# A delta-rule recurrence over 16 chunks, from one chain of states to a forward chain and a backward chain of products that meet at state 12

## The chip, the cores and the metric

The kernel runs on all eight cores of one Trainium2 chip. Every core runs the same program on its own data: two batch rows of 512 positions, and in each row four tiles of 128 positions, so that each core delivers one tile of one row. The time is that of the device in microseconds, of the slowest core. The median of three runs before the change is 226.29 us (226.26 to 226.91).

## The reference, cut to what matters

The network is a decoder of two layers, each with an attention, a cross attention and a feed-forward part of a shared expert and eight more. The change is in the attention of the second layer, a delta-rule recurrence over the positions, for each of four heads (keys of 32, values of 64):

```
def step(S, inp):
    qt, kt, vt, bt = inp
    pred = jnp.einsum('bhk,bhkv->bhv', kt, S)
    vd = bt[..., None] * (vt - pred)
    S = S + kt[..., None] * vd[..., None, :]
    o = jnp.einsum('bhk,bhkv->bhv', qt, S)
    return (S, o)
_, oT = jax.lax.scan(step, S0, (qT, kT, vT, bT))
```

Behind it come an RMS norm of o over the 64 values, a projection, a residual and a layer norm. Then the cross attention of the second layer and its feed-forward part follow, which is the last stage.

## The kernel before, in words

The 512 positions are 16 chunks (NC) of 32 (CH), four to a tile of 128 (CT = 4, HT = 4 tiles). Only the last tile's outputs are wanted, but the state S must be carried through all chunks before it. With the inverse of each chunk's triangular system known, u (the new values) and w (what is taken off by the old state) of each chunk are matrices, and the state obeys S[n+1] = S[n] - M[n] S[n] + K[n]^T u[n] with M[n] = K[n]^T w[n], per head a 32x32 matrix times 32x64.

What this trace touches, in the order of TensorE's queue, after the copies of u and w to SBUF (L718, L719 on ScalarE, L1218, L1219 on VectorE):

- keep_warm (L1326) issues matmuls on a dummy tile that nobody reads. W holds their numbers; W[17] = 8 of 512 columns stand ahead of the wait for the copies.
- L1644 transposes w, L1649 forms the 64 matrices M in fp32 on 32x32 tiles of the array, L1658 (d_new) forms K^T u of a chunk, four matmuls; four chunks' worth stand ahead of the loop. W[18] = 12 warming matmuls of 256 columns follow.
- The loop over n from 1 to 14: wait for state n, four matmuls M[n] S[n] (L1687) into the PSUM place that holds the new product already, four matmuls of the new product three chunks ahead (L1658), from chunk 12 on eight matmuls of the state against w and q (L1669), then W[9] = 3 or W[21] = 2 warming matmuls. VectorE adds the old state (L1231) and tells TensorE.
- L1704 makes the outputs of the last tile. ScalarE squares them (L734), VectorE copies and sums them (L1244, L1247), TensorE transposes (L1710), ScalarE copies (L737), TensorE projects (L1717). GpSimd raises the mean square to the power -1/2 (L418, the helper root), and VectorE scales and adds with it (L1252). VectorE's layer norm follows (up to L848), while W[11] = 20 warming matmuls run; TensorE's transpose L1320 waits for it.

Engines work their queues in order. Two queues beside the chain matter. ScalarE's has, behind the copy of M (L724), the weights of experts 7 and 8 of the last stage: high part (high_f, L521) and scaling (scale_f, L528) of each. GpSimd's has the low parts (L487), for experts 4 to 8, each waiting for its scaling, and only behind all five the power for the output norm (L418):

```
for e in range(BY_DVE_F, NE):

    pool.wait_ge(s("f_scaled"), e - BY_DVE_F + 1)
    nc.gpsimd.tensor_tensor(fw[:, 1, e, :], f_stage[:, e % FSLOTS, :], fw[:, 0, e, :],
                            ALU.subtract).then_inc(s("f_split_pool"), 1)
root(GH, rt[:, 0, 0:GH], rt[:, 2, 0:GH])
```

These GpSimd lines are the same in both kernels. The order of all work is written out by hand; nothing plans it.

## Time and profile before

| what | value |
|---|---|
| median of three runs | 226.29 us |
| the profiled execution | 225.82 us |
| its span, slowest core | 224.0 us |
| spans of the eight cores | 221.2 to 224.0 us |
| TensorE / VectorE / ScalarE / GpSimd busy | 91% / 61% / 56% / 28% |
| recurrence: first copy of M to L1704, core 2 | 163.5 to 178.8 us |

### The profile page before, as it was taken

Reading aid. Unit: us, or ns where it says so; the run is one execution under the profiler, and the core shown is the slowest. Engines: PE = TensorE matmul, PEld = TensorE weight load, DVE = VectorE, ACT = ScalarE, POOL = GpSimd, SP = SyncE. Lnnn points to the kernel's source line nnn. Section 1 sums busy time; section 2 is a strip of 40 time slices with the busy share of each in tenths; the row PEclk is TensorE's granted clock in tenths of the full one; section 3 lists DMA queues with packets and bytes.
Section 4 is the critical chain, followed back from the end, with each engine's and each line's share of the span. In section 5 each row is a group of like instructions: output and inputs, shape, how many; then the busy total and the mean of one; then the engine's idle time right before and its main releaser. Section 6 shows DMA issues by size and latency. Waiting matters only on the chain.

```text
span 224.0 us, 5912 instructions; the slowest of 8 cores (221.2 to 224.0 us)
## 1 busy us (share of the span) xinstructions
PE 203.0 (91%) x2477; PEld 144.3 (64%) x2477; DVE 136.9 (61%) x413; ACT 125.4 (56%) x260; POOL 62.9 (28%) x54
## 2 busy tenths in 40 slices
PE   7899998889599999999999999849979999989982
PEld 3338974757494577777779475729756554847881
DVE  2836977766527495988778996771313252043974
ACT  2027789897331899989897058813180041504560
POOL 7000005999900000000000104029955021010651
PEclk9999999999769999999999999997999999999998
DMA  5999995003670000303030300000000000000000
GB/s 115 260 356 343 237 325 151 3 0 105 194 230 0 0 3 0 110 0 110 0 108 0 105 3 0 4 0 7 3 6 3 3 3 0 0 0 3 0 4 12
DMA packets 6946, 15.72 MB, mean 70 GB/s; under 512 B 1779, under 2 KB 3675, under 8 KB 6824
## 3 DMA queue, kind: packets, MB, share of 16 engines
q1 hardware_dynamic: 6920, 15.35, 22.6%
q8 instruction: 19, 0.31, 0.6%
q14 instruction: 7, 0.06, 0.1%
HBM read 15.28 MB, written 0.07 MB: 68 GB/s over the span
## 4 chain that ended last, share of the span: by engine, by line
PE 60%; DVE 14%; POOL 9%; ACT 8%; issue 4%; DMA 2%; POOLq 0%; SPq 0%; ACTq 0%; DVEq 0%
PE ps L1326 15%; PE ps L1510 8%; PE ps L1523 7%; POOL arena L424 5%; PE ps L1622 4%; POOL cwf L436 3%; DMA arena<-in_x_oth 2%; PE ps L1320 2%; ACT hid L641 2%; ACT arena L646 2%; PE ps L1393 2%; POOL arena L431 2%; PE ps L1465 2%; ACT arena L592 2%; DVE hid L1196 1%
## 5 line engine op out<-in xcount | busy, mean ns | idle before, releaser
L1326 PE MATMUL ps<-warm 128*128 128x512 f16 (+1 forms) x255 | 57.2, 365 | 1.2 <-DVE warm L978 1.2
L1326 PEld LDWEIGHTS ps<-warm 128*128 128x128 f16 x255 | 23.8, 100 | 24.0 <-issue 2.1
L1078 DVE SCALAR_TENSOR_TENSOR arena<-hid,arena 128x512 f16<-128x512 f32 x36 | 23.6, 688 | 8.1 <-ACT arena L646 8.0
L1523 PEld LDWEIGHTS ps<-cwf,arena 128*128 128x128 f16 x432 | 24.8, 98 | 1.9
L1523 PE MATMUL ps<-cwf,arena 128*128 128x128 f16 x432 | 25.4, 219 | 0.0
L641 ACT ACTIVATE hid<-ps,fb 128x512 f32<-128x512 f32 x36 | 23.9, 687 | 2.2 <-PE ps L1510 2.2
L1510 PE MATMUL ps<-arena,cwf 128*128 128x512 f16 x108 | 24.8, 379 | 0.0
L424 POOL TENSOR_TENSOR arena<-arena,sm 128x616 f32<-128x616 f32 x8 | 13.5, 1689 | 31.5 <-DVE sm L1041 31.4
L646 ACT ACTIVATE arena<-hid 128x512 f16<-128x512 f32 x36 | 21.8, 636 | 0.0
L446 POOL MEMSET wx<- 128x512 f32 x1 | 0.5, 524 | 62.9 <-DVE pre L1067 62.9
L1510 PEld LDWEIGHTS ps<-arena,cwf 128*128 128x128 f16 x108 | 10.3, 99 | 11.0
L592 ACT ACTIVATE arena<-ps,sm 128x77 f32<-128x77 f32 x64 | 14.9, 385 | 0.5 <-DVE sm L1036 0.5
L1465 PE MATMUL ps<-arena 128*128 128x128 f32 (+1 forms) x80 | 12.2, 310 | 2.9 <-DVE arena L1032 2.9
L1465 PEld LDWEIGHTS ps<-arena 128*128 128x128 f32 (+1 forms) x80 | 11.4, 222 | 3.7 <-DVE arena L1032 3.4
L487 POOL TENSOR_TENSOR arena<-arena 128x1152 f16<-128x1152 f32 x5 | 11.7, 2366 | 2.6 <-ACT arena L528 2.6
L418 POOL TENSOR_TENSOR rt<-rt,minus_half 128x1 f32<-128x1 f32 (+1 forms) x6 | 3.7, 624 | 29.4 <-DVE rt L819 19.4
L1067 DVE SCALAR_TENSOR_TENSOR pre<-ps,comb,pre 128x128 f32<-128x128 f32 x40 | 11.7, 342 | 0.4 <-PE ps L1790 0.2
L1776 PE MATMUL ps<-hid,arena 128*128 128x128 f16 x162 | 10.5, 219 | 0.9 <-DVE hid L1294 0.9
L1421 PE MATMUL ps<-arena,xT 128*128 128x308 f32 x32 | 10.6, 421 | 0.0
L509 ACT ACTIVATE xT<-ps,cols 128x512 f32<-128x512 f32 x3 | 2.3, 777 | 14.6 <-PE ps L1320 14.6
L521 ACT ACTIVATE arena<-arena 128x1152 f16<-128x1152 f32 x9 | 10.4, 1156 | 0.0
L1776 PEld LDWEIGHTS ps<-hid,arena 128*128 128x128 f16 x162 | 9.4, 98 | 1.5 <-DVE hid L1294 1.2
(299 smaller groups left out, 365.5 us busy)
## 6 DMA issues: line engine op xcount, KB each, us to landing
arena<-in_fw SPq DMA_DIRECT2D x9, 576.0 KB, 3.8
arena<-in_cw SPq DMA_DIRECT2D x5, 512.0 KB, 19.6
hid<-in_cw SPq DMA_DIRECT2D x4, 512.0 KB, 10.2
wx<-in_wxkv SPq DMA_DIRECT2D x1, 768.0 KB, 7.6
tabs<-in_tabs SPq DMA_DIRECT2D x1, 764.0 KB, 18.8
wx<-in_wxq SPq DMA_DIRECT2D x1, 512.0 KB, 8.5
wx<-in_wxo SPq DMA_DIRECT2D x1, 512.0 KB, 8.7
rows<-in_rows SPq DMA_DIRECT2D x1, 452.0 KB, 16.4
```

Source lines behind the costliest of these rows:

```text
L424: nc.gpsimd.tensor_tensor(unit(u), unit(u), per_head(u, B_RS).unsqueeze(2).to_broadcast([P, UH, CTX]), ALU.mult).then_inc(s("b_prob"), 1)
L487: nc.gpsimd.tensor_tensor(fw[:, 1, e, :], f_stage[:, e % FSLOTS, :], fw[:, 0, e, :], ALU.subtract).then_inc(s("f_split_pool"), 1)
L592: ins = nc.scalar.activation(unit(u)[:, j, :], score_ps(u)[:, j // UC, j % UC, :], ACT.Exp, bias=per_head(u, B_MAX)[:, j:j + 1])
L641: nc.scalar.activation(hid[:, g % 2, c, :], ps[:, c, :], ACT.Gelu_apprx_tanh, bias=fb1[:, g, c:c + 1], scale=1.0 / (XS * WS)).then_inc(s(" ...
L646: nc.scalar.activation(hp[:, g % 2, 0, c - 1, :], hid[:, g % 2, c - 1, :], ACT.Copy, scale=HS).then_inc(s("c_high"), 1)
L1067: ins = nc.vector.scalar_tensor_tensor(pre[:, t, :], y, by, pre[:, t, :], ALU.mult, ALU.add)
L1078: nc.vector.scalar_tensor_tensor(hp[:, g % 2, 1, c, :], hid[:, g % 2, c, :], HS, hp[:, g % 2, 0, c, :], ALU.mult, ALU.subtract).then_inc(s ...
L1326: mm(ps[:, bank, at:at + w], warm[:, 0:128], warm[:, 0:w], start=start, stop=True, skip_group_check=not start)
L1465: ins = mm(ps[:, Y_BANK[t], 0:128], b_pT[0:w, k, :], b_vo[0:w, k, :], start=(k == 0), stop=(k == XK - 1))
L1510: ins = mm(ps[:, c, :], cw[:, p, g, 128 * c:128 * c + 128], xs[:, q, :], start=(i == 0), stop=(i == 2))
L1523: ins = mm(ps[:, 4 + g % 2, 128 * t:128 * t + 128], hp[:, g % 2, p, c, 128 * t:128 * t + 128], cw[:, q, g, F0 + D * c:F0 + D * c + D], sta ...
L1776: ins = mm(ps[:, 2 + 2 * (g % 2) + up, P * c:P * c + P], fw[:, p, g, o:o + P], f_xs[:, q, :], start=(i == 0 and c == 0), stop=(i == 2), sk ...
```

## The change

The chain of fourteen states is cut. A forward chain makes states 1 to 6 as before. Beside it a backward chain multiplies the transitions (I - M) of chunks 11 to 6 together, from the right end on: in each iteration TensorE multiplies one more transition to the product (two PSUM banks in turn) and ScalarE copies the product to d_Q. Each chunk's new product K^T u is multiplied with the product of the transitions behind it and summed in one PSUM place, JOI3; for this the new products of chunks 6 to 10 are copied to SBUF. The join adds the product of all six transitions times state 6, which gives state 12. States 13 to 15 follow as before.

The identity goes into the transitions: four matmuls of an identity with 192 columns put it into PSUM ahead of M, the sign of w is turned in its copies, and VectorE copies the state and adds nothing. For chunks 6 to 10 the transposed M is made too (20 more matmuls), as weights for the backward products. The warming matmuls W[18] are gone; W[9] and W[21] stay in the loops. PSUM banks are dealt out anew.

On ScalarE the fold copies stand behind the copy of M, and the high parts of experts 7 and 8 and the scaling of 7 behind these. The scaling of 8 stands behind the copy L737. Some semaphores share a name (d_pass_act for two, and so on); the waits are the same. VectorE makes the identity, two small instructions, in the expert stage.

```diff
+        FIRST, LAST = CT * OT // 2, CT * OT
+        FOLDED = range(FIRST, LAST - 1)
...
+        STEPS = (*range(FIRST), LAST - 1, *range(LAST, NC - 1))
+        M_BANK, JOI3, FOLD_BANKS = 4, 7, (5, 6)
+        def step_ps(n):
+            if n == LAST - 1:
+                return ps[:, JOI3, 0:GV]
+            o = GV * (0 if n < CT else 3 if n < FIRST else 4)
+            return ps[:, n % CT, o:o + GV]
...
+        LATER_NEW = {1: (4,), 2: (5, 12), 3: (13, 14)}
...
+            act.wait_ge(s("d_fold_ps"), 1)
+            nc.scalar.activation(d_S[:, FIRST + 1:FIRST + 3, :], ps[:, 2:4, GV:2 * GV], ACT.Copy)
+            nc.scalar.activation(d_S[:, LAST - 2:LAST, :],
+                                 bass.AP(tensor=ps[:, :, :].tensor, offset=512 + GV,
+                                         ap=[[8 * 512, P], [512 + GV, 2], [1, GV]]), ACT.Copy).then_inc(s("d_fold"), 1)
+            for j in range(len(FOLDED)):
+                act.wait_ge(s("d_fold_ps"), j + 2)
+                nc.scalar.activation(d_Q[:, j, :], ps[:, FOLD_BANKS[j % 2], 0:GK], ACT.Copy).then_inc(s("d_fold"), 1)
             for e in (7, 8):
                 high_f(e)
-                scale_f(e)
+            scale_f(7)
...
             act.wait_ge(s("d_oT_ps"), 1)
-            nc.scalar.activation(d_oT, ps[:, 5, 0:2 * P].rearrange("p (w n) -> p w n", w=2), ACT.Copy).then_inc(
+            nc.scalar.activation(d_oT, ps[:, 1, 0:2 * P].rearrange("p (w n) -> p w n", w=2), ACT.Copy).then_inc(
                 s("d_oT"), 1)
+            scale_f(8)
             table(ACT.Exp)
...
+            link(nc.vector.tensor_reduce(sm[:, 192:224], ident[:, :].rearrange("p (g j) -> p j g", j=CH), AX.X, ALU.add))
+            nc.vector.tensor_copy(eye_b[:, :], sm[:, 192:224])
...
-            for n in range(NC - 1):
-                step = ps[:, SB[n % len(SB)], GV * (n // len(SB)):GV * (n // len(SB)) + GV]
-                dve.wait_ge(s("d_step"), n + 1)
+            nc.vector.tensor_copy(d_m[:, 2:CT, :], ps[:, M_BANK + 2:M_BANK + CT, 0:(HT + 2) * GK]).then_inc(s("d_m"), 1)
+            for k, n in enumerate(STEPS):
+                dve.wait_ge(s("d_step"), k + 1)
                 if n == 0:
-                    ins = nc.vector.tensor_copy(d_S[:, 1, :], step)
-                else:
-                    ins = nc.vector.tensor_tensor(d_S[:, n + 1, :], step, d_S[:, n, :], ALU.add)
-                ins.then_inc(s("d_state"), 1)
-                dve.wait_ge(s("d_state"), n + 1)
+                    nc.vector.tensor_copy(d_S[:, 1:2 * CT + 2:2 * CT, :],
+                                          ps[:, 0, 0:2 * GV].rearrange("p (n v) -> p n v", v=GV)).then_inc(s("d_state"), 1)
+                    continue
+                nc.vector.tensor_copy(d_S[:, n + 1, :], step_ps(n)).then_inc(s("d_state"), 1)
...
             keep_warm(W[17], 7)
+            for c in range(CT):
+                mm(ps[:, M_BANK + c, 0:(HT + 2) * GK], ident_b[:, :], eye_b[:, :].unsqueeze(1).to_broadcast([P, HT + 2, GK]),
+                   start=True, stop=False, skip_group_check=True)
             pe.wait_ge(s("d_uw"), 2)
-            nc.tensor.transpose(ps[:, 4, 0:128], d_w[:, OT, :], ident[:, :]).then_inc(s("d_wT_ps"), 1)
+            nc.tensor.transpose(ps[:, 0, 0:128], d_w[:, OT, :], ident[:, :]).then_inc(s("d_wT_ps"), 1)
             for c in range(CT):
                 q = slice(CH * c, CH * c + CH)
                 for t in range(HT):
                     for h in range(GH):
-                        ins = mm(ps[GK * h:GK * h + GK, c, GK * t:GK * t + GK], d_w[q, t, GK * h:GK * h + GK],
-                                 d_kq[q, t, h, :], start=True, stop=True, tile_position=(CH * c, GK * h))
+                        k, wk = slice(GK * h, GK * h + GK), d_w[q, t, GK * h:GK * h + GK]
+                        ins = mm(ps[k, M_BANK + c, GK * t:GK * t + GK], wk, d_kq[q, t, h, :], start=False, stop=True,
+                                 tile_position=(CH * c, GK * h), skip_group_check=True)
+                        if CT * t + c in FOLDED:
+                            o = HT * GK + GK * (t - 1)
+                            ins = mm(ps[k, M_BANK + c, o:o + GK], d_kq[q, t, h, :], wk, start=False, stop=True,
+                                     tile_position=(CH * c, GK * h), skip_group_check=True)
...
+            for n in FOLDED:
+                if n % CT:
+                    d_new(n, new_ps(n), n < LAST - 2, True)
+            for n in range(1, AHEAD):
+                ins = d_new(n, step_ps(n), False, False)
+            ins.then_inc(s("d_fold_ps"), 1)
             pe.wait_ge(s("d_wT"), 1)
-            for n in range(AHEAD):
-                ins = d_new(n)
-            ins.then_inc(s("d_step"), 1)
-            keep_warm(W[18], SB[2], 2 * P, 2 * P, False)
+            d_new(2 * CT, new_ps(2 * CT), True, True)
+            d_new(0, step_ps(0), False, True).then_inc(s("d_step"), 1)
             pe.wait_ge(s("d_m"), 2)
-            for n in range(1, NC - 1):
-                t, c = divmod(n, CT)
-                o = GV * (n // len(SB))
+            d_new(LAST - 1, step_ps(LAST - 1), True, False)
+            for n in range(1, FIRST):
+                j = n - 1
+                m = LAST - 2 - j
+                pe.wait_ge(s("d_fold"), j + 1)
                 pe.wait_ge(s("d_state"), n)
-                for h in range(GH):
-                    k = slice(GK * h, GK * h + GK)
-                    ins = mm(ps[k, SB[n % len(SB)], o:o + GV], d_m[k, c, GK * t:GK * t + GK], d_S[k, n, :],
-                             start=False, stop=True, tile_position=(GK * h, GK * h), skip_group_check=True)
-                ins.then_inc(s("d_step"), 1)
-                if n + AHEAD - 1 < NC - 1:
-                    d_new(n + AHEAD - 1)
-                if n >= CT * OT:
-                    d_against_state(n)
-                keep_warm(W[9] if n < CT * OT else W[21], SB[(n + 2) % len(SB)], 2 * P, 2 * P, False)
-            pe.wait_ge(s("d_state"), NC - 1)
-            d_against_state(NC - 1)
-            keep_warm(W[20], SB[1])
+                in_heads(step_ps(n), lambda k: to_next(k, n), lambda k: d_S[k, n, :], False, True).then_inc(s("d_step"), 1)
+                in_heads(ps[:, FOLD_BANKS[j % 2], 0:GK], lambda k: to_last(k, m), lambda k: folded(k, m + 1), True,
+                         True).then_inc(s("d_fold_ps"), 1)
+                if j >= 1:
+                    in_heads(step_ps(LAST - 1), lambda k: folded(k, m + 2), lambda k: d_S[k, m + 2, :], False, False)
+                for later in LATER_NEW.get(n, ()):
+                    d_new(later, step_ps(later), False, False)
+                keep_warm(W[9], M_BANK, 2 * P)
+            in_heads(step_ps(LAST - 1), lambda k: folded(k, FIRST + 1), lambda k: d_S[k, FIRST + 1, :], False, False)
+            pe.wait_ge(s("d_fold"), len(FOLDED) + 1)
+            pe.wait_ge(s("d_state"), FIRST)
+            in_heads(step_ps(LAST - 1), lambda k: folded(k, FIRST), lambda k: d_S[k, FIRST, :], False, True).then_inc(
+                s("d_step"), 1)
+            keep_warm(W[21], 3, 2 * P)
+            for n in range(LAST, NC):
+                at = STEPS.index(n - 1) + 1
+                pe.wait_ge(s("d_state"), at)
+                if n < NC - 1:
+                    in_heads(step_ps(n), lambda k: to_next(k, n), lambda k: d_S[k, n, :], False, True).then_inc(
+                        s("d_step"), 1)
+                d_against_state(n)
+                if n < NC - 1:
+                    keep_warm(W[21], 3, 2 * P)
+            keep_warm(W[20], 3)
             pe.wait_ge(s("d_causal"), 1)
...
```

## Rows read from the trace of the kernel before

**Rows 1.** The page, part 1: busy time, share of the span, instructions.

```profile
PE 203.0 (91%) x2477; PEld 144.3 (64%) x2477; DVE 136.9 (61%) x413; ACT 125.4 (56%) x260; POOL 62.9 (28%) x54
```

**Rows 2.** The cores: span and mean granted clock.

```profile
core 2: 224.0 us, clock 0.974
...
core 6: 224.0 us, clock 0.979
```

**Rows 3.** Order in time, core 2, two steps of the chain: start, length, engine, line.

```profile
167.56 0.26 PE L1687 MATMUL ps<-arena,cwf 32*32 32x64 f32 x4
...
167.91 0.50 PE L1326 MATMUL ps<-warm 128*128 128x256 f16 x3
168.01 0.22 DVE L1231 TENSOR_TENSOR arena<-ps,arena 128x64 f32<-128x64 f32 x1 [0.54 <-PE ps L1687]
...
168.34 0.26 PE L1687 MATMUL ps<-arena,cwf 32*32 32x64 f32 x4
...
175.36 0.13 PEld L1687 LDWEIGHTS ps<-arena,cwf 32*32 32x32 f32 x5 [0.21 <-DVE arena L1231]
...
175.81 0.39 PE L1326 MATMUL ps<-warm 128*128 128x256 f16 x2
...
176.14 0.26 PE L1687 MATMUL ps<-arena,cwf 32*32 32x64 f32 x4
```

**Rows 4.** Order in time, core 2, the lead-in.

```profile
160.20 1.90 PE L1326 MATMUL ps<-warm 128*128 128x512 f16 x8
...
160.66 0.68 DVE L1219 COPY arena<-ps 128x512 f32<-128x512 f32 x1
...
162.14 1.25 PE L1649 MATMUL ps<-arena 32*32 32x32 f32 x126
...
163.23 0.38 PE L1658 MATMUL ps<-arena 32*32 32x64 f32 x14
...
165.10 0.34 PE L1658 MATMUL ps<-arena 32*32 32x64 f32 x16 [1.50 <-issue]
...
165.38 1.48 PE L1326 MATMUL ps<-warm 128*128 128x256 f16 x12
...
166.80 0.26 PE L1687 MATMUL ps<-arena,cwf 32*32 32x64 f32 x4
```

**Rows 5.** DMA queues: packets, MB, share; the run, then core 2 from 162.5 to 164.

```profile
q8 instruction: 19, 0.31, 0.6%
...
q8 instruction: 1, 0.02, 4.1%
```

**Rows 6.** Order in time, core 2, copies out of PSUM.

```profile
162.25 0.28 ACT L721 ACTIVATE wx<-ps 128x128 f32<-128x128 f32 x1 [2.37 <-PE ps L1644]
...
165.54 0.22 DVE L1229 COPY arena<-ps 128x64 f32<-128x64 f32 x1 [1.65 <-PE ps L1658]
```

**Rows 7.** Stretches of core 6: busy times by engine, granted clock, DMA.

```profile
163.50:167.00 3.50, 3.45 (x44) 2.24 (x43) 0.22 (x1) 3.03 (x3) 2.61 (x2) 0.51 0.02 5
```

**Rows 8.** Order in time, core 6, its transition block.

```profile
160.35 1.25 PE L1649 MATMUL ps<-arena 32*32 32x32 f32 x126
```

**Rows 9.** Order in time, core 2, ScalarE and GpSimd beside and behind the chain.

```profile
164.94 1.16 ACT L528 ACTIVATE arena<-arena 128x1152 f32<-128x1152 f32 x1
...
166.18 4.70 POOL L487 TENSOR_TENSOR arena<-arena 128x1152 f16<-128x1152 f32 x2 [2.61 <-ACT arena L528]
...
180.67 0.38 ACT L737 ACTIVATE wx<-ps 128x256 f32<-128x256 f32 x1 [0.53 <-PE ps L1710]
180.88 1.03 POOL L418 TENSOR_TENSOR rt<-rt,minus_half 128x4 f32<-128x4 f32 x1 [10.00 <-DVE rt L1248]
...
182.18 4.48 PE L1326 MATMUL ps<-warm 128*128 128x512 f16 x20
...
184.96 0.35 DVE L848 TENSOR_SCALAR res<-pre,bn,rt 128x128 f32<-128x128 f32 x1 [0.67 <-POOL rt L418]
...
186.50 0.27 PE L1320 MATMUL ps<-ident,res 128*128 128x128 f32 x1
```

More of the change, by code:

```diff
@@ L1648, in _, with d_new, in_heads, folded @@
                     for h in range(GH):
-                        ins = mm(ps[GK * h:GK * h + GK, c, GK * t:GK * t + GK], d_w[q, t, GK * h:GK * h + GK],
-                                 d_kq[q, t, h, :], start=True, stop=True, tile_position=(CH * c, GK * h))
+                        k, wk = slice(GK * h, GK * h + GK), d_w[q, t, GK * h:GK * h + GK]
[5 more added lines that the diff above has]
+                                     tile_position=(CH * c, GK * h), skip_group_check=True)
             ins.then_inc(s("d_mt"), 1)
-            def d_new(n):
+            def d_new(n, out, start, stop):
                 t, c = divmod(n, CT)
-                q, o = slice(CH * c, CH * c + CH), GV * (n // len(SB))
+                q = slice(CH * c, CH * c + CH)
                 for h in range(GH):
-                    ins = mm(ps[GK * h:GK * h + GK, SB[n % len(SB)], o:o + GV], d_kq[q, t, h, :], d_u[q, t, h, :],
-                             start=(n < len(SB)), stop=(n == 0), tile_position=(CH * c, GK * h),
+                    k = slice(GK * h, GK * h + GK)
+                    ins = mm(out[k, :], d_kq[q, t, h, :], d_u[q, t, h, :], start=start, stop=stop,
+                             tile_position=(CH * c, GK * h), skip_group_check=True)
+                return ins
+            def in_heads(out, left, right, start, stop):
+                for h in range(GH):
+                    k = slice(GK * h, GK * h + GK)
+                    ins = mm(out[k, :], left(k), right(k), start=start, stop=stop, tile_position=(GK * h, GK * h),
                              skip_group_check=True)
                 return ins
+            def folded(k, n):
+                return to_next(k, LAST - 1) if n == LAST - 1 else d_Q[k, LAST - 2 - n, :]
             def d_against_state(n):
@@ L1668, in d_against_state @@
                         k = slice(GK * h, GK * h + GK)
[L1669 removed]
+                        ins = mm(ps[CH * c:CH * c + CH, 4 + h, GV * w:GV * w + GV], side[k, :], d_S[k, n, :],
                                  start=(w == 0), stop=(w == 0), tile_position=(GK * h, CH * c),
@@ L1703, in _ @@
                     q = slice(CH * c, CH * c + CH)
-                    ins = mm(ps[q, h, GV:2 * GV], d_P[q, h, :], d_u[q, OT, h, :], start=False, stop=True,
+                    ins = mm(ps[q, 4 + h, GV:2 * GV], d_P[q, h, :], d_u[q, OT, h, :], start=False, stop=True,
                              tile_position=(CH * c, CH * c), skip_group_check=True)
             ins.then_inc(s("d_o_ps"), 1)
-            keep_warm(W[13], 6)
+            keep_warm(W[13], 3)
             pe.wait_ge(s("d_on"), 2)
             for w in range(2):
-                ins = nc.tensor.transpose(ps[:, 5, 128 * w:128 * w + 128], d_o[:, 128 * w:128 * w + 128], ident[:, :])
+                ins = nc.tensor.transpose(ps[:, 1, 128 * w:128 * w + 128], d_o[:, 128 * w:128 * w + 128], ident[:, :])
             ins.then_inc(s("d_oT_ps"), 1)
-            keep_warm(W[10], 6)
+            keep_warm(W[10], 3)
             pe.wait_ge(s("d_wdo"), 1)
```

52 lines of the change are left out of this document (31 added, 21 removed).

## The prediction

> **What bounds the kernel now.** I read the page first, then the cores, then the order in time of the stretch that the change touches, then the stretch behind it. The page has TensorE busy for 91% of the span, with two records per fp32 matmul [rows 1]; that says little, since much of it is warming matmuls, so the question is what each wait ends on. Cores 2 and 6 end last, both at 224.0 us [rows 2], and all steps below use core 2, whose run took 225.82 us with what lies around the span. The recurrence is a chain of 14 equal steps. One runs from 167.56 to 168.34, 0.78 us: four step matmuls and four new-product matmuls take 0.35 us until the three warming ones begin, those and the hand-over 0.43; meanwhile VectorE starts at 168.01, 0.45 after the step matmuls, takes 0.22, and the next step begins 0.11 later [rows 3]. Near the end a step has twelve small matmuls and two warming ones: 0.45 and 0.33, again 0.78 [rows 3]. So VectorE's chain and TensorE's own queue are both just full: four more 64-column matmuls cost 0.10 us, a warming one 0.11, and nothing that is added to a step is free. Fourteen such steps from 166.8 [rows 4] end at 177.7, 10.9 us.
>
> **The lead-in.** Ahead of the chain the order in time shows 8 warming matmuls at 160.20, the transition block at 162.14 (64 matmuls, 128 records, 1.07 us), two groups of new products, and then 1.5 us in which TensorE waits for nothing that the profile shows, in the middle of matmuls without any wait in the code, until 165.10 [rows 4]. There is one instruction packet, 16 KB, in the 1.5 us around it, and 19 in the run [rows 5], that is one for 130 matmul records [rows 1]. I read this gap as TensorE having used up its instructions: it runs through some 130 records, and the next block comes no sooner than about 2.8 us after the one before it was entered. From the block's first matmul to the end of the gap it is 2.96 us [rows 4].
>
> The Trainium skill, "Runtime: NRT & Kernel Launch", section "Instruction fetch mechanics", says that instructions come in blocks of 16 KB, fetched while the one before executes, and that the cost of a crossing is mostly hidden. The packet size agrees with [rows 5]; the hiding does not agree with the 1.5 us of [rows 4]. What its rule would make of the time is the first rival.
>
> **The change, in the lead-in.** (1) Four identity matmuls of 192 columns stand ahead of the wait for the copies. A warming matmul of 512 columns takes 0.21 (8 in 1.7 us), so these take 0.08 each, 0.32 together. VectorE's copy ends at 161.34, half a microsecond before the warming ones end [rows 4], so TensorE is late there and pays all of it: the block starts at 162.46. If the copy were late instead it would be 0; I take 0.32. (2) The block grows by 20 matmuls, 0.33 us at its rate. With 168 records it no longer fits ahead of the gap: after about 140 of them the instructions are used up, and TensorE resumes, as before, 2.96 after the start, at 165.42. The other 14 matmuls take 0.23. (3) Instead of two new products after the gap there are nine until the first state, at 0.105 each 0.95. From the last of them to VectorE's copy it is 0.23 [rows 4, 6], the copy is now 128x128 (0.29, between the 0.22 for 64 columns [rows 6] and 0.68 for 512 [rows 4]), hand-over 0.1. First step: 165.42 + 0.23 + 0.95 + 0.23 + 0.29 + 0.10 = 167.22. The twelve warming matmuls, 1.4 us [rows 4], are gone, or it would be later still. Before, the first step was at 166.80 [rows 4]: +0.42. (4) Copies of the transition block, now 384 columns a side, take some 0.5 (ScalarE has 0.28 for 128 columns and 0.38 for 256 [rows 6, 9]; VectorE's slope is 1.03 ns a column). They run beside the new products and end before the state copy does. The negation that moves into the copies of w, and the two tiny VectorE instructions in the expert stage, cost nothing that I can see: that stage's chain is TensorE's, and VectorE waits there.
>
> **The change, in the chain.** 14 steps become nine: five double iterations, the join, and states 12 to 14. An iteration has, beside the step, four 32-column matmuls (0.07, from the block), from the second on four of the join, and none to eight new products, with three warming ones each. TensorE's time is 0.35 + 0.07 + 0.43 = 0.85 for three of them, and with eight more matmuls 0.35 + 0.21 + 0.07 + 0.43 = 1.06 for two; 4.67 together. The backward chain has its own round: its matmuls sit behind the step's, ScalarE then copies 128x32, which no row has; the bounds are 0.15 and 0.28 [rows 6], I take 0.2 by the nearest, so a round of some 0.8 us, hidden under 0.85. Were ScalarE to take 0.28 it would be 0.88 and cost 0.1 in all. Then the join (0.10 for its last-but-one product, 0.78) and three plain steps, 2.34. From the first step to the last state: 4.67 + 0.88 + 2.34 = 7.89 against 10.9, so 3.0 saved, where nine of 0.78 would have saved 3.9. (5) The next instruction block is used up about 20 records into the first iteration, and is there 2.8 us after the one before, at 168.2 instead of 167.6: +0.65, bounds 0 and 1.0. With (1) to (3): -3.0 + 0.65 + 0.42 = -1.93 at the last state. Further blocks are 3 us or more apart.
>
> **The change, behind the chain.** This decides. The low part of expert 8 of the last stage is GpSimd's work (L487), and stands in its queue ahead of the power for the output norm (L418 at 180.88). Before, the last scaling for it was over on ScalarE long before. Now ScalarE's queue is: fold copies, two high parts, one scaling, the squares, the copy of the transposed output, and only then scaling 8. The copy ends at 181.05 in the old order of time, scaling 1.16 makes 182.2, GpSimd 2.35 a piece makes 184.65, and only now comes the power, 1.03 (a rough span), instead of at 180.88 [rows 9]. So the power, and L1252 behind it, is 3.8 us late. Of that 1.1 is hidden: the state behind it ends at 185.31, and TensorE is busy with 20 warming matmuls until 186.4 and transposes at 186.50 [rows 9]. Cost 2.7 us, in which TensorE has nothing to do. Bounds: 2.2 if the power's rough span hides half a microsecond, 3.2 the other way. The three earlier copies of ScalarE, 3.5 us, end 8 us after the first step, two before the squares are due; they cost nothing.
>
> **The clock.** On core 6 the granted clock was 0.51 from 163.5 to 167 [rows 7], the lower of the two levels, 1.2 GHz; ahead of that TensorE had only small matmuls and its gap. Cores 0 and 5 show the same, core 2 and the rest do not. Core 6 entered the transition block 1.8 us before core 2 [rows 4, 8] and ends with it [rows 2], so the lower clock (and a slightly longer gap) cost it 1.8. In the new lead-in the full-size warming matmuls are gone, and the stretch of small matmuls and gaps lasts from 162.5 to 168 in place of 3.2 us, so I expect the lower clock on all cores, at 0.4 to 1.8 us each, depending on whether it falls on the stalls or on the iterations. Since one of the two slowest cores paid already, I add 0.5 to the slowest; bounds 0 and 1.8.
>
> **Sum.** -1.93 + 2.7 + 0.5 = +1.27. The profiled execution, 225.82, would be 227.1. It is 0.47 below the median of the runs shown, 226.29; on that the forecast is **227.5 us**.
>
> **Rivals.** First, the fetching is hidden: neither the gap nor the second stall is there (for it: the packet is the only evidence of a cause; against it: the gap is at the same instruction on every core). Then the block starts at 162.46, ends 1.39 later, the first step is at 165.42, the last state at 173.3 instead of 177.7: -4.4, with the late power -1.7, and no low clock: 224.6. This is the case on the faster side; its place is the 1.5 us in front of 165.10, and it decides as soon as more than about 2 us of stalls are gone. By the page's rule named above the time would be this one. Second, the middle is thinner than my sum: iterations at 0.78, because matmuls on other tiles overlap more, (-0.8) and no second stall (-0.65): 226.1. Rows 3 speak against the first half, since twelve matmuls did cost more than eight. Third, the low clock comes again behind the chain: TensorE idles 2.7 us there, more than in the gap in front of the low clock of core 6. The 12 warming matmuls behind the transpose, 0.21 each, would then take twice as long, in good part beyond what they cover: +1.7, 229.2. Against it: full-size warming matmuls stand on both sides of the idle time.
>
> **How the numbers follow.** What a measurement of this kernel can tell from no change is 0.3%, 0.68 us, so the same lies from 225.6 to 227.0. The forecast's case has 0.44 (226.9 to 228.5, nearly all slower), the third rival 0.14 (slower), the second 0.21 (same, a quarter of it faster), the first 0.21 (faster). That gives faster 0.26, same 0.17, slower 0.57. The range takes in the first and third: 224.4 to 229.4; the forecast's own is 226.7 to 228.5.
>
> **What would show it.** Right: GpSimd's last 2.35 us piece starts behind ScalarE's copy of the transposed output and the power behind that, with TensorE idle 2 to 3 us before its transpose; a gap inside the larger transition block; iterations of 0.85 and 1.06 us. Wrong: the power at once behind VectorE's variance; iterations at 0.78 or the first step 1.5 us earlier; or a first step later than 167.5, which the clock would explain. The forecast fails if the last state comes more than 3 us earlier, or if the late power is not waited for.

## The result and the profile after

The changed kernel takes 231.0 us (median of four runs, 229.91 to 231.88); the kernel before, timed beside it, 226.3. The ratio is 1.020, with a 95% interval from 1.013 to 1.026: slower, as forecast, but by 4.5 us instead of 1.2, and outside the range of 224.4 to 229.4. The profiled execution took 231.88 us, and its slowest core is core 4 with a span of 230.1, against 224.0 for core 2 before [rows 2]. That execution is the slowest of the four, so its rows show a somewhat larger loss than the median. Rows of these two kernels are compared between these two cores; for the other kernels the core is named. Some executions, of the kernel before too, are slow ones, in which a core or two keep the lower clock much longer; the ratios leave them out, and of the profiles only that of e10 is one (core 6, from 165 to 186 us).

The slowest core of the changed kernel (span, mean granted clock) and rows of its page:

```profile
core 4: 230.1 us, clock 0.955
...
PE 204.6 (89%) x2533; PEld 144.3 (63%) x2533; DVE 136.4 (59%) x410; ACT 126.9 (55%) x267; POOL 63.0 (27%) x54
...
q8 instruction: 20, 0.33, 0.5%
```

TensorE has 56 records more than before [rows 1], one instruction packet more than before [rows 5], and a lower mean clock on the slowest core.

The order in time, changed kernel, core 4, lead-in and the first iterations (start, length, engine, line; in brackets the idle time ahead and what ended it, where "issue" stands for a wait on nothing that the profile shows):

```profile
161.09 1.90 PE L1365 MATMUL ps<-warm 128*128 128x512 f16 x8
...
162.83 0.49 PE L1683 MATMUL ps<-eye_b,ident_b 128*128 128x192 bf16 x4
...
163.16 0.27 PE L1686 MATMUL ps<-ident,arena 128*128 128x128 f32 x1
...
163.36 0.40 PE L1692 MATMUL ps<-arena 32*32 32x32 f32 x22
...
166.27 0.26 PE L1692 MATMUL ps<-arena 32*32 32x32 f32 x5 [1.36 <-issue]
...
167.53 0.29 DVE L1269 COPY arena<-ps 128x128 f32<-128x128 f32 x1 [0.18 <-PE ps L1706]
...
167.96 0.31 PE L1714 MATMUL ps<-arena,cwf 32*32 32x64 f32 x8 [0.24 <-DVE arena L1269]
...
168.43 0.20 ACT L761 ACTIVATE cwf<-ps 128x32 f32<-128x32 f32 x1 [0.63 <-PE ps L1714]
169.64 0.42 PE L1706 MATMUL ps<-arena 32*32 32x64 f32 x4 [1.23 <-issue]
...
170.74 0.44 PE L1714 MATMUL ps<-arena,cwf 32*32 32x64 f32 x8
...
171.63 0.82 PE L1365 MATMUL ps<-warm 128*128 128x256 f16 x3
...
172.38 0.44 PE L1714 MATMUL ps<-arena,cwf 32*32 32x64 f32 x8
...
174.03 0.44 PE L1714 MATMUL ps<-arena,cwf 32*32 32x64 f32 x8
...
175.46 0.31 PE L1714 MATMUL ps<-arena,cwf 32*32 32x64 f32 x8
```

The transition block begins at 163.36, its gap ends at 166.27, the first step of the chain is at 167.96. A second gap ends at 169.64. After it the iterations are 1.64, 1.65 and 1.43 us apart, and three warming matmuls last 0.82 us where they lasted 0.50 [rows 3]. The stretches of core 4 say why (columns: stretch, its length, busy time and instructions of each engine, granted clock, DMA share, GB/s):

```profile
163.00:168.50 5.50, 3.80 (x273) 3.17 (x271) 1.01 (x3) 1.29 (x5) 0.87 (x1) 1.00 0.02 6
168.50:175.40 6.90, 5.76 (x120) 3.26 (x120) 0.73 (x4) 0.72 (x4) 0.00 (x0) 0.51 0.01 2
188.30:190.50 2.20, 0.07 (x1) 0.00 (x0) 1.39 (x6) 0.00 (x0) 0.55 (x1) 1.00 0.00 0
192.50:195.80 3.30, 3.30 (x9) 1.27 (x8) 0.74 (x3) 0.00 (x0) 0.48 (x1) 0.50 0.00 0
```

From 168.5 to 175.4 the granted clock is 0.51, the lower of the two levels; 3.5 us of it was what three cores had before [rows 7]. It comes a second time, behind the idle time that the late power leaves. That place, in the order in time:

```profile
182.38 0.38 ACT L774 ACTIVATE wx<-ps 128x256 f32<-128x256 f32 x1 [0.53 <-PE ps L1786]
182.66 1.15 ACT L556 ACTIVATE arena<-arena 128x1152 f32<-128x1152 f32 x1
...
183.89 4.48 PE L1365 MATMUL ps<-warm 128*128 128x512 f16 x20
183.89 2.37 POOL L515 TENSOR_TENSOR arena<-arena 128x1152 f16<-128x1152 f32 x1 [2.15 <-ACT arena L556]
...
186.21 1.03 POOL L446 TENSOR_TENSOR rt<-rt,minus_half 128x4 f32<-128x4 f32 x1
...
190.59 0.33 PE L1359 MATMUL ps<-ident,res 128*128 128x128 f32 x1 [2.22 <-DVE res L886]
...
191.61 4.44 PE L1365 MATMUL ps<-warm 128*128 128x512 f16 x12
...
195.88 0.27 PE L1808 MATMUL ps<-ident,cwf 128*128 128x128 f32 x1
```

The power is at 186.21, behind scaling 8 on ScalarE and the low part on GpSimd, as the prediction said; TensorE then waits 2.2 us for L886. And the twelve warming matmuls behind the transpose take 4.27 us until L1808, where 0.21 each would be 2.5.

To compare kernels whose cores start this part at different times I take four marks from the order in time of each core: the start of the inverse's product (L1622 before, L1661 after), of the transition block, of the outputs (L1704, L1780), and the end of the span. The table has the median over the eight cores of one profiled execution, in us.

| kernel | ratio (95%) | inverse to block | block to outputs | outputs to end |
|---|---|---|---|---|
| before | | 11.69 | 16.70 | 45.21 |
| changed | 1.020 (1.013 to 1.026) | 12.29 | 17.27 | 49.58 |
| e1_scale_back | 1.004 (1.001 to 1.008) | 12.26 | 17.07 | 45.86 |
| e2_scale_moved_only | 1.019 (1.011 to 1.027) | 11.80 | 18.08 | 48.51 |
| e3_before_blocks_shifted | 1.003 (0.999 to 1.007) | 12.97 | 16.14 | 45.21 |
| e4_back_shifted_filled | 1.005 (1.000 to 1.010) | 13.45 | 17.05 | 45.66 |
| e5_root_first | 1.003 (0.998 to 1.007) | 12.32 | 17.09 | 45.47 |
| e6_back_and_root_first | 1.003 (0.998 to 1.009) | 12.25 | 16.80 | 45.46 |
| e7_all_filled | 1.001 (0.995 to 1.007) | 12.04 | 16.72 | 45.47 |
| e8_before_filled | 0.992 (0.986 to 0.998) | 11.91 | 15.84 | 45.22 |
| e9_two_chains_filled | 1.006 (1.002 to 1.011) | 12.13 | 18.01 | 45.46 |
| e10_before_filled_early | 0.999 (0.995 to 1.003) | 11.93 | 16.48 | 45.22 |
| e11_before_filled_less | 0.995 (0.992 to 0.998) | 12.04 | 15.91 | 45.22 |
| e12_two_chains_filled_less | 0.994 (0.991 to 0.998) | 12.02 | 15.00 | 45.46 |

The middle column hides two groups of cores before: 16.42 to 16.70 on five, 18.18 to 18.44 on cores 0, 5 and 6, which had the lower clock there. How many cores have it differs from execution to execution: e2 has the code of the kernel before in that stretch, the lower clock on five cores, and 18.08 for 16.70. So a difference of about 1 us in this column can come from the clock alone.

### The profile page after: what moved, and what is told of

Same layout as the page of the kernel before. It is cut to its first block, busy times and chain, and to the rows that moved or that the text cites. A ratio compares the mean times of both kernels' runs of the same rounds, so it can differ in the third digit from the quotient of the medians.

```text
span 230.1 us, 6017 instructions; the slowest of 8 cores (225.3 to 230.1 us)
## 1 busy us (share of the span) xinstructions
PE 204.6 (89%) x2533; PEld 144.3 (63%) x2533; DVE 136.4 (59%) x410; ACT 126.9 (55%) x267; POOL 63.0 (27%) x54
## 4 chain that ended last, share of the span: by engine, by line
PE 57%; DVE 15%; POOL 11%; ACT 9%; issue 5%; DMA 2%; POOLq 0%; SPq 0%; ACTq 0%; DVEq 0%
PE ps L1365 12%; PE ps L1549 8%; PE ps L1562 7%; POOL arena L452 4%; PE ps L1661 4%; POOL cwf L464 3%; DMA arena<-in_x_oth 2%; PE ps L1359 2%; ACT hid L669 2%; ACT arena L674 2%; PE ps L1432 2%; PE ps L1504 2%; PE ps L1714 2%; POOL arena L459 2%; ACT arena L620 2%
## 5 line engine op out<-in xcount | busy, mean ns | idle before, releaser
L1365 PE MATMUL ps<-warm 128*128 128x512 f16 (+1 forms) x227 | 56.4, 394 | 1.2 <-DVE warm L1016 1.2
L1365 PEld LDWEIGHTS ps<-warm 128*128 128x128 f16 x227 | 22.2, 103 | 24.9 <-issue 4.7
L523 POOL TENSOR_TENSOR hid<-hid 128x384 f16<-128x384 f32 x8 | 7.2, 916 | 10.4 <-ACT hid L802 10.4
```

Source lines behind the costliest of these rows:

```text
L1365: mm(ps[:, bank, at:at + w], warm[:, 0:128], warm[:, 0:w], start=start, stop=True, skip_group_check=not start)
```

## The experiments

**The queue of ScalarE and GpSimd.** The first question was how much of the loss is the place of one scaling. Three kernels: the changed one with the scaling of 8 where it was (e1), the kernel before with only this moved (e2), and the changed one with the power taken ahead of the last low part on GpSimd, the scaling still late (e5).

```diff
e1, on the changed kernel
             scale_f(7)
+            scale_f(8)
...
-            scale_f(8)
e2, on the kernel before
             for e in (7, 8):
                 high_f(e)
-                scale_f(e)
+            scale_f(7)
...
+            scale_f(8)
e5, on the changed kernel, GpSimd's loop over the low parts
+                if e == NE - 1:
+                    root(GH, rt[:, 0, 0:GH], rt[:, 2, 0:GH])
...
-            root(GH, rt[:, 0, 0:GH], rt[:, 2, 0:GH])
```

> The changed kernel, with the scaling of expert 8 back beside that of expert 7, ahead of the squares. Queue theory: the power for the output norm starts at once behind VectorE's variance, TensorE no longer idles 2.7 us before its transpose, and with no idle time the low clock behind the chain (186 to 195 on six cores) goes too: from the first output matmul to the end 45.2 us on every core, as before the change, against 49.6 or 47.9; the time falls by 4.4 us to about 226.7. Rival (the tail is slow for another reason, such as the clock alone): falls by less than 1 us, the 47.9 us stay.

> The kernel before, with one thing of the change: the scaling of expert 8 behind ScalarE's copy of the transposed output. Queue theory: the power starts 3.8 us later, TensorE idles 2.7 us; +2.7 us on cores where the clock holds and +4.4 where it falls, so 229 to 231 against 226.3. Rival (hidden, for the 20 warming matmuls cover it): within 0.7 us of the kernel before.

> The changed kernel with GpSimd's queue turned round at one place: the power for the output norm ahead of the low part of expert 8; ScalarE's late scaling stays. Queue theory: the same 4.4 us come back as in e1 and no 0.6 us are left: from the first output matmul to the end 45.2 to 45.4 us on all cores, time 226 to 227. Rival (ScalarE's late scaling itself delays the chain, through its table load or its place): the tail stays above 46.5.

Measured: moving the scaling alone makes the kernel before 1.9% slower, 4.3 us, as much as the whole change. Undoing it alone takes the changed kernel from 1.020 to 1.004. The outputs-to-end column of e2 has 47.64 to 47.69 on four cores and 49.33 to 49.36 on three others, and 50.64 on core 0. So the late power costs 2.4 us as long as the clock holds and 1.7 more where it falls behind it (on core 0 it stayed low longer). The order in time of e2, core 0:

```profile
181.37 1.16 ACT L528 ACTIVATE arena<-arena 128x1152 f32<-128x1152 f32 x1
...
182.60 2.37 POOL L487 TENSOR_TENSOR arena<-arena 128x1152 f16<-128x1152 f32 x1 [14.48 <-ACT arena L528]
...
184.93 1.03 POOL L418 TENSOR_TENSOR rt<-rt,minus_half 128x4 f32<-128x4 f32 x1
...
189.30 0.48 PE L1321 MATMUL ps<-ident,res 128*128 128x128 f32 x1 [2.22 <-DVE res L849]
```

It is the same sequence with the same 2.22 us of waiting, in a kernel with one chain. The two ways out, e1 and e5, end within 0.4 us of each other (45.86 and 45.47). Since e5 leaves the scaling late and only reorders GpSimd, the late scaling has its price through GpSimd's order alone; on ScalarE itself it costs nothing that shows. I combined both in e6, from which the later kernels start.

> Both: scaling back as in e1 and the power ahead of the low part of expert 8. Tail 45.2, which takes 0.4 to 0.6 us off e1. The middle is as in e1: 16.1 to 17.7 us from the transition block to the outputs, with the low clock on all cores. Time 225.5 to 227, ratio to the kernel before 0.998 to 1.003. This is the change without the tail: if the middle alone gained what was forecast (1.9 us less the 0.5 of the clock) it would be 224.9.

It measured 1.003, as e5, and the power now follows VectorE at once (e6, core 2):

```profile
182.37 1.03 POOL L446 TENSOR_TENSOR rt<-rt,minus_half 128x4 f32<-128x4 f32 x1 [0.85 <-DVE rt L1287]
```

With the queue out of the way the two chains are still no gain: block to outputs is 16.80 where 14.4 had been forecast without the clock. The tail was expected at 45.2 and is 45.46 in every kernel with two chains and a punctual power; where these last 0.24 us come from is not shown.

**Are the gaps instruction fetches?** If a gap comes because TensorE has run through its instructions, it sits at a count of instructions, and other instructions ahead of it move it. e3 puts 50 tiny matmuls in place of two of the eight warming ones ahead of the kernel before's block; e4 does the same in e1 and fills the place behind its block.

```diff
e3, on the kernel before; e4 the same on e1
-            keep_warm(W[17], 7)
+            for i in range(50):
+                q = slice(CH * (i % CT), CH * (i % CT) + CH)
+                mm(ps[q, 4 + i % CT, 0:CH], warm[q, 0:CH], warm[q, 0:CH], start=True, stop=True,
+                   tile_position=(CH * (i % CT), CH * (i % CT)))
+            keep_warm(6, 7)
e4 also, behind the block
+            keep_warm(6, 3)
```

> The kernel before, with the 8 warming matmuls ahead of the transition block replaced by 50 tiny ones (32x32, f16) and 6 of the old ones: about the same time, 48 more matmul records of instructions. Fetch theory: the instruction block begins 48 records earlier in the work, so the 1.5 us gap leaves its place behind the 16 new-product records, moves into the transition block (near record 97) and shrinks below 0.5 us, and the low clock at 163 to 167 does not come: faster by 1.2 to 2.5 us, 224 to 225. Rival (the gap belongs to the new-product matmuls or to a wait that the profile does not show): 1.2 to 1.7 us at the same place, time unchanged.

> The changed kernel with three things: the scaling back as in e1, the tiny matmuls of e3 ahead of the identity matmuls, and 6 warming matmuls between the transition block and the new products, where TensorE would wait for instructions anyway. Fetch theory: no gap inside the transition block, none in the first iteration, one behind the warming matmuls under 0.5 us; first iteration 4.5 us behind the block's start (after the change 4.1 to 5.1 with gaps at both places), clock full in the chain on most cores: last tile's outputs 14 to 14.5 us behind the block's start instead of 15.8 to 18.0; time 223 to 224.5. Rival (the low clock comes from the small matmuls and not from the gaps): the clock still falls in the chain and the time is above 225.5.

The order in time of e3, core 4:

```profile
157.37 0.37 PE L1644 MATMUL ps<-warm 32*32 32x32 f16 x23
...
158.98 0.33 PE L1644 MATMUL ps<-warm 32*32 32x32 f16 x25 [1.24 <-issue]
...
160.75 1.02 PE L1653 MATMUL ps<-arena 32*32 32x32 f32 x96
...
162.99 0.39 PE L1653 MATMUL ps<-arena 32*32 32x32 f32 x25 [1.22 <-issue]
```

Before, there was one gap, behind 16 new-product records [rows 4]. Now there is one among the 50 tiny matmuls and one inside the block, after 96 of its records: the gap moved forward with the instructions added, and is not tied to an operation, a copy or a buffer. That the gap moves was expected; that it would shrink below 0.5 us and the time fall to 224 to 225 was not borne out: 1.22 us are left here, and two cores (4 and 6) still have the lower clock in the chain. The time is the same (1.003, the interval holds 1): what the block to outputs gains, 0.6, the stretch ahead of it loses, 1.3. In e4 the middle is 15.57 to 15.85 on three cores and 17.7 to 18.8 on four, the difference between cores without and with the lower clock; its time, 228.1, is far from the 223 to 224.5 expected. So a shift alone is worth nothing; the fetches come as often as before.

The spacing is in the DMA view: in the changed kernel's core 4 three packets land between 163 and 172 us, from 164.0, 167.4 and 170.9, 3.4 to 3.5 us apart.

```profile
q8 instruction: 3, 0.05, 2.1%
```

The gaps end at 166.27 and 169.64, 2.2 to 2.3 us behind the first two of these; core 2 before has its packet at 162.8 [rows 5] and the end of its gap at 165.10.

The strongest sign is a count of TensorE's records from the first of the inverse's product on. In every kernel but e10 and on every core, each idle time above 0.45 us that ends on "issue", up to the first iterations of the chain, stands behind record 153, 281, 409, 537 or 665: steps of 128, whatever operation is there. Further into the chain the count is off by one or two in three kernels (e4, e7, e12). Record 281 lies in the inverse's product itself, which has 384 (core 4, changed kernel):

```profile
158.81 2.35 PE L1661 MATMUL ps<-hid,cwf 32*32 32x96 f32 x103 [0.43 <-issue]
```

Record 537 is the gap in the changed kernel's block and the one behind 16 new products before; record 665 is the gap in the first iteration. In e3 the two gaps are 409 and 537. Record 409, which falls 12 records into the changed kernel's block, shows no gap there: ahead of it stand eight large warming matmuls, few records and 1.7 us of work.

**Filling the gap.** If TensorE lacks instructions there, a few large warming matmuls, which are few instructions and long work, cost nothing in the gap's place and keep the array busy. e8 does it with the kernel before, e7 and e9 with two chains.

```diff
e8, on the kernel before, ahead of the gap (the first line) and behind it
+            keep_warm(5, 5)
...
-            keep_warm(W[18], SB[2], 2 * P, 2 * P, False)
+            keep_warm(4, SB[2], 2 * P, 2 * P, False)
e7, on e6: in the block, and ahead of the first iteration
+                if c == 2:
+                    keep_warm(6, 3)
...
+            keep_warm(3, M_BANK, 2 * P)
e9, on e6: in the block as e7, and in the first iteration
+                if j == 0:
+                    keep_warm(4, M_BANK)
```

> e6 and warming matmuls where TensorE waits for instructions: 6 of 512 columns in the middle of the transition block, 3 of 256 while it waits for the first state. Clock theory: the gap in the block shrinks below 0.5 us, the first iteration stays 4.6 to 5.1 us behind the block's start, the clock stays full on most cores, outputs 14.4 to 15.3 us behind the block's start; time 223.5 to 225. Rival (the iterations themselves are too slow, clock or not): the clock is full and the outputs still come 16 us or more behind the start.

> The kernel before with five warming matmuls of 512 columns ahead of the gap, between the transition block and the new products, and 4 instead of 12 of 256 behind it. Fetch theory: the gap shrinks from 1.2 to 1.7 us to below 0.5 us for nothing, since the instructions come at the same time; the first step comes 0.8 us earlier, 3.6 to 3.9 us behind the block's start, and the low clock at 163 to 167 goes: 16.4 to 18.4 us from block to outputs become 15.6 to 16, time 224 to 225.5. Rival (the gap follows the matmuls, not the time): 1.2 us or more remain and the first step comes 0.5 us or more later than before.

> As e7, but instead of three small warming matmuls ahead of the first iteration four of 512 columns inside it, behind the first backward product, where the second gap of 1.3 to 2.0 us lies. Clock theory: the second gap shrinks below 0.9 us for nothing and the low clock behind it goes on most cores; outputs 15.6 to 16.2 us behind the block's start (e7: 15.9 to 18.0, e6: 16.1 to 17.3), time 224.5 to 226. Instruction theory (blocks of instructions come no faster than one in 3.4 to 3.7 us, and this kernel has 56 records more than the one before between the inverse and the outputs): even with a full clock no core is faster from the inverse to the outputs than e8's 27.0 to 28.0 us.

e8 is faster than the kernel before: 0.992 (0.986 to 0.998), 1.8 us. Its order in time and its stretch, core 6, which had the lower clock before [rows 7]:

```profile
163.66 1.25 PE L1326 MATMUL ps<-warm 128*128 128x512 f16 x5
...
165.41 0.37 PE L1658 MATMUL ps<-arena 32*32 32x64 f32 x21 [0.24 <-issue]
...
166.26 0.26 PE L1688 MATMUL ps<-arena,cwf 32*32 32x64 f32 x4
...
163.00:167.00 4.00, 3.76 (x146) 2.15 (x132) 0.88 (x3) 3.20 (x4) 0.99 (x2) 1.00 0.00 0
```

Of the gap 0.24 us is left (0.5 on cores 4 and 7), the first step comes 3.82 after the block's start instead of 4.66 [rows 4], and the clock is full there on all eight cores. It is not this execution alone: over all runs that the ratios count, the mean clock of a core is 0.985 or more on 44 of 48 cores of e8, on 122 of 288 of the kernel before, and on none of 208 of the changed kernel, e1, e5 and e6.

With two chains the same did not hold, and what was expected of the clock failed. e7 removed the first gap; the second stayed with 1.4 to 1.9 us from one start to the next, and seven cores still had the lower clock, mostly for 3.4 us instead of 6.8. e9 put four warming matmuls into the first iteration for that second gap, and has it all the same, 1.2 to 2.0 us counted the same way, with the lower clock on six cores. The order in time of e9, core 1, and its stretch behind it:

```profile
165.64 0.31 PE L1716 MATMUL ps<-arena,cwf 32*32 32x64 f32 x8 [0.24 <-DVE arena L1269]
165.75 0.26 PE L1716 MATMUL ps<-cwf 32*32 32x32 f32 x6
167.80 0.31 PE L1716 MATMUL ps<-cwf 32*32 32x32 f32 x2 [1.80 <-issue]
168.05 1.89 PE L1365 MATMUL ps<-warm 128*128 128x512 f16 x4
...
166.90:173.80 6.90, 6.00 (x102) 3.02 (x103) 0.45 (x2) 0.59 (x3) 0.00 (x0) 0.51 0.01 2
```

The instructions end two records ahead of the filling: after the step's 8 records and 6 of the backward product's 8. The filling stands behind the gap, where it only adds work at the lower clock, 1.89 us instead of the 0.85 of four at 0.21. Two cores (5 and 6) kept the full clock and had 15.75 from block to outputs; the others 17.2 to 19.6.

**Fewer instructions.** Last, e10 asks whether more warming matmuls ahead of the inverse's product (22 for 8) give that stage time by a full clock; e11 and e12 leave 8 matmuls of the block out, those of chunks 0 and 15, whose results no step reads.

```diff
e10, on e8
-            keep_warm(W[8], 6)
+            keep_warm(22, 6)
e11, on e8; e12 the same on e9
                 for t in range(HT):
+                    if CT * t + c in (0, NC - 1):
+                        continue
```

> e8 and 14 more warming matmuls (22 for 8) ahead of the inverse's product, where TensorE idles 3.3 us and nearly every core has the low clock afterwards. Clock theory: the clock stays full through the stage and it takes 1.2 to 1.7 us less than its 9.9: time 223.3. Instruction theory: the stage has 384 records, three blocks of instructions, and at 3.4 to 3.7 us each it is held by them: less than 0.6 us less, time within 0.5 us of e8's 224.85, ratio 0.990 to 0.993.

> e8 without the 8 matmuls of the transition block for chunks 0 and 15, whose results no step reads: 16 records, 32 instructions less. By TensorE's time 0.13 us less in the block; by the instruction theory up to 0.4 us from the block's start to the outputs (16 of 128 records of 3.5 us), ratio 0.989 to 0.992.

> e9 without the same 8 matmuls (the identity stands for them; no step reads them). Instruction theory: the first gap starts later or goes, the second starts 16 records later, behind more of the first iteration: 0.3 to 0.5 us less from the block's start to the outputs than e9; by TensorE's time alone 0.13.

In e10 the clock of the stage is full: on core 5, before and in e10,

```profile
151.00:154.00 3.00, 3.00 (x109) 3.00 (x105) 1.00 (x2) 0.58 (x2) 3.00 (x4) 0.69 0.02 5
```

```profile
151.00:154.00 3.00, 2.62 (x125) 2.44 (x120) 0.92 (x2) 0.98 (x2) 3.00 (x4) 1.00 0.02 5
```

At the lower clock TensorE is busy all the time; at the full one it does 125 records in 3 us instead of 109 and has idle time in between, and the stage is no shorter in the end (11.93 for 11.69). The idle time ends on "issue" again (e10, core 5):

```profile
152.07 2.59 PE L1622 MATMUL ps<-arena,hid 32*32 32x96 f32 x115 [0.38 <-issue]
...
155.53 2.67 PE L1622 MATMUL ps<-hid,cwf 32*32 32x96 f32 x117 [0.61 <-issue]
...
162.44 0.81 PE L1326 MATMUL ps<-warm 128*128 128x512 f16 x3 [0.55 <-issue]
```

By the count above they stand behind records 139, 267 and 523, here and on the other cores, each 14 earlier than 153, 281 and 537 in the other kernels: 14 warming matmuls were added ahead. That stretch is held by the rate at which instructions come, one block of 128 records in 3.5 us here, and a faster array only waits for them.

The time of e10 was expected 0.990 to 0.993 and is 0.999 (0.995 to 1.003), so what e8 had gained is gone, or nearly, as the intervals just overlap. The third row says where: the same 14 records move the next place too, from behind the five filling matmuls and 11 new-product records to behind two of the five. Only these two are still ahead of the gap, and 0.5 to 1.6 us of it are back; the two cores with 1.64 us (2 and 6) are those that have the lower clock in the chain.

e11 gains nothing over e8 (0.995 for the 0.989 to 0.992 expected, intervals overlap). e12 is 0.994 (0.991 to 0.998), against 1.006 for e9, with 8 matmuls, 16 records, less. That is enough to let the filling of e9 stand ahead of the place where the instructions end: by the count it moves from 14 to 30 records into the first iteration, and on core 0 an idle time of 0.33 us stands just there. No core has a gap above 0.9 us from the inverse's product to the outputs, and none the lower clock between block and outputs. Block to outputs is 15.00, the shortest of all kernels, 3 us less than e9, where 0.3 to 0.5 were expected; part of that is the clock, which the expectation left out. Its iterations (core 4), and its stretch:

```profile
164.37 0.31 PE L1718 MATMUL ps<-arena,cwf 32*32 32x64 f32 x8 [0.24 <-DVE arena L1269]
...
166.32 0.31 PE L1718 MATMUL ps<-arena,cwf 32*32 32x64 f32 x8
...
167.34 0.31 PE L1718 MATMUL ps<-arena,cwf 32*32 32x64 f32 x8
...
168.35 0.26 PE L1718 MATMUL ps<-arena,cwf 32*32 32x64 f32 x4
...
169.21 0.30 PE L1718 MATMUL ps<-arena,cwf 32*32 32x64 f32 x6
...
164.00:170.00 6.00, 5.76 (x179) 3.46 (x171) 1.34 (x6) 1.30 (x8) 0.00 (x0) 1.00 0.01 3
```

1.02, 1.01 and 0.86 us, where the prediction had 1.06, 1.06 and 0.85, and the changed kernel at the lower clock had 1.64 and 1.65 for the first two. The three kernels that beat the one before, e8, e11 and e12, are at most 0.3% apart and can't be told from each other. In the middle e12 is 0.84 us shorter; 0.11 ahead of the block and 0.24 behind the outputs go back. So in these runs two chains are as good as one chain whose gap is filled, and no better.

## Why the prediction was wrong in size, step by step

The direction was right, and so were the late power and the iterations at full clock. The step that failed is the clock: +0.5 in the chain and nothing behind it, measured 2.2 and 1.7; the second fetch gap, +0.65, was too small as well, by 0.7.

On core 4 against core 2 before the span is longer by 6.06: 0.30 at the start of the inverse's product, 0.92 from there to the block, 0.48 from the block to the outputs, 4.36 behind them. The sum had +0.32, -1.75 (with the clock's 0.5 in it) and +2.7.

- **The late power, +2.7: right.** Outputs to end is 47.9 on the two cores whose clock held there (1 and 6), 45.21 before: 2.7. e2 and e5 show its cause by doing it alone and undoing it alone. The power's own share is 2.4 (e2); the rest is the 0.24 that e5 and e6 keep. By the prediction's own terms GpSimd's last piece ends at 184.56 and not 184.65, which changes the sum by 0.1.
- **The third rival, +1.7: it came in addition.** On six of eight cores the clock fell behind TensorE's idle time, 49.5 to 49.6 for 47.9, the very price named. The step that failed is the choice between forecast and rival: I gave the rival 0.14 as something in place of the forecast, because full-size warming matmuls stand on both sides. They did not keep the clock.
- **The identity matmuls, +0.32: right**, 0.33 from 162.83 to the transpose at 163.16. The other 0.59 of the 0.92 was not forecast: it is the gap behind record 281 of the inverse's product, 0.43 us of idle time at 158.81, and the product takes that much longer than on core 2 before, which shows none. The change is not its cause as far as the rows go: core 3 of the kernel before has 0.61 us of idle time at the same record.
- **The gap in the block, and the first step: right.** 4.60 from block to first step for 4.76. The copies took what was taken for them: 0.29 for 128x128, 0.20 for ScalarE's 128x32.
- **The iterations, 0.85 and 1.06: right at full clock** (e12), hidden in the changed kernel by the clock.
- **The second fetch gap, +0.65 with bounds 0 and 1.0: too small.** Core 4 shows 1.23 for the matmul, and other cores up to 2.0 between two starts. The working took 2.8 us from block to block; the packets are 3.4 to 3.5 apart. On core 4 that is some 0.7 more, on the path. So the step that was mis-sized is the time from block to block. Its place was right: 20 records into the first iteration (8 of the step, 8 of the backward product, 4 new ones).
- **The clock in the chain, +0.5 with bounds 0 and 1.8: the largest miss.** I took core 6 before, 3.5 us of lower clock at a price of 1.8, as the most, and subtracted that one slow core had it already. It came for 6.8 us on seven cores and 10.2 on core 1. For core 4: from first step to outputs the forecast without clock is 9.67 (7.89, 0.65 and the 1.13 from the last state to L1704 in the order of before); measured are 12.57; 0.7 of the difference is the gap, so 2.2 is the clock. The iterations of 1.64, 1.65 and 1.43, forecast at 1.06, 1.06 and 0.85, make 1.75 of it.

The miss is 6.06 - 1.27 = 4.79 us: 1.66 behind the outputs, 0.90 ahead of the block (0.59 of it the gap in the inverse's product), and 2.23 between, which is 0.7 for the gap and 1.7 for the clock beyond the 0.5 booked, less 0.16 of the lead-in.

The first rival, fetches hidden, is refuted: the gaps are there, stand at steps of 128 records, move with the count of instructions (e3, e10), are absorbed by work that needs few of them (e8) and vanish behind it with 16 records less (e12). The Trainium skill, "Runtime: NRT & Kernel Launch", section "Instruction fetch mechanics", has the crossing of a block mostly hidden. Behind the eight large warming matmuls the trace agrees; among the 32x32 matmuls of the block and the chain it does not: on core 4, 1.36 and 1.23 us of idle time are not hidden. The second rival (iterations at 0.78, no second gap) is refuted by the same rows.

Open stay two things that no run separates: which gap brings the lower clock and which does not (in e9 core 4 fell and core 5 did not, both with 1.24 us between two starts), and why the gap behind record 281 is there on some cores and not on others. It does not go with the two chains: e8, e10 and e11, with one chain, take 11.91 to 12.04 from inverse to block for 11.69 before.

## What to carry to other kernels

Before an instruction is moved back in one engine's queue, list what stands behind its consumer in the consumer's own in-order queue: here one scaling that nobody needed soon held a power that everybody waited for, and cost more than the rest of the change. Where TensorE works on many small fp32 tiles, count instructions as well as columns: a change that shortens a chain but adds 56 records can lose it again in fetches, and here the lower clock mostly came behind that idle time. Such a place is worth filling with a few large matmuls, but they must stand ahead of the instruction where the block ends; two records behind it (e9) they cost time, ahead of it (e8, e12) the kernel becomes 0.6 to 0.8% faster. And whoever adds instructions anywhere ahead moves the place: in e10 14 warming matmuls some 15 us earlier undid the filling of e8. So count the records, here 128 to a block, whenever the order changes.

## What the runs showed of the hardware

In and behind the transition block, where its work was 32x32 tiles, TensorE stood without instructions for 1.2 to 1.7 us (before) and 0.8 to 1.8 us (changed kernel), always at a step of 128 records, and the place moved with the number of instructions, not with the code. The packets came 3.4 to 3.5 us apart in the changed kernel's block and chain. In the inverse's product the full clock gave 125 records in 3 us for 109 at the lower one, and still no shorter stage. The lower clock in the chain lasted 6.8 us on seven cores of the changed kernel (10.2 on the eighth) where it had lasted 3.4 on three cores before, and it came behind a stretch in which TensorE was idle or had small matmuls, although full-size warming matmuls stood close by. Cores of one execution differ in it: 15.75 and 19.55 us for the same stretch of e9.
